# Order of the direct stores and the table stores in a relational graph layer's table stage

### What is the reference?

```python
# 12500 nodes with 64 features, 200000 edges sorted by dst, 64 relations
W = jnp.einsum('rb,bio->rio', comp, basis)
msg = x[src] * edge_weight
s = segment_sum(msg, etype * N + dst, num_segments=R * N).reshape(R, N, -1)
h = relu(jnp.einsum('rni,rio->no', s, W) + bias)
y = h + relu(x @ res_w.T + res_b)
y = (y - mean(y, axis=0)) * rsqrt(var(y, axis=0) + BN_EPS) * gamma + beta
out = layernorm(x + y, axis=-1)
```

### What does the change do?

Before, three direct stores are issued ahead of the first tile, and then each tile t is followed by direct store t + 3. After, tile 0 comes first, and then each direct store b follows tile b + 1; past the last tile the direct stores go on alone. The stores themselves, their waits and what they move are the same.

```diff
--- before.py
+++ after.py
@@ -66,7 +66,7 @@
 RING = 6
 RING_AT = 2 * ROW
 ROWS_AT = RING_AT + RING * BATCH * F
-AHEAD = 3
+BEHIND = 1
 FIRST_COLUMNS = 2 * BATCH
 BASES_TURN = 4
 LOAD_TURN = 5
@@ -327,16 +327,14 @@
                 sp.dma_start(x_direct[:, bass.ds(b * BATCH * F, BATCH * F)],
                              direct_rows[:, s, :, :].rearrange("p k f -> p (k f)")).then_inc(direct_stored[s], 16)
 
-            for b in range(AHEAD):
-                store_direct(b, b, 0)
+            store_tile(0, 0)
             with sp.Fori(0, NODE_TILES // RING) as lap:
                 for s in range(RING):
-                    store_tile(RING // 2 * lap + s // 2, s % 2)
-                    store_direct(RING * lap + s + AHEAD, (s + AHEAD) % RING, lap + (s + AHEAD) // RING)
-            for t in range(NODE_TILES // RING * RING, NODE_TILES):
-                store_tile(t // 2, t % 2)
-                store_direct(t + AHEAD, (t + AHEAD) % RING, (t + AHEAD) // RING)
-            for b in range(NODE_TILES + AHEAD, BATCHES):
+                    store_tile(RING // 2 * lap + (s + BEHIND) // 2, (s + BEHIND) % 2)
+                    store_direct(RING * lap + s, s, lap)
+            for b in range(NODE_TILES // RING * RING, BATCHES):
+                if b + BEHIND < NODE_TILES:
+                    store_tile((b + BEHIND) // 2, (b + BEHIND) % 2)
                 store_direct(b, b % RING, b // RING)
 
             table_stored(sp)
```

### What did one profiled run look like?

How to read it: one execution, slowest core, us unless ns; L and a number is a source line. 1 busy time by engine, 2 the same in 40 slices (tenths; PEclk the granted TensorE clock), 3 DMA queues, 4 the chain that set the end, 5 groups by cost and what they waited for, 6 DMA issues and landing times.

```text
span 2058.0 us, 39101 instructions
## 1 busy us (share of the span) xinstructions
PE 1582.6 (77%) x11264; PEld 1026.9 (50%) x11264; DVE 1107.8 (54%) x3162; ACT 420.7 (20%) x585; POOL 1534.8 (75%) x1597
## 2 busy tenths in 40 slices
PE   4898999999993777777677767878777778787854
PEld 2333433333331555655565556656555566565644
DVE  5756766656663554454545555444445454544447
ACT  4333333333331111111111111111111111111133
POOL 7777777777777777777777777777777777777763
PEclk8999999999997899899987998787899977878777
DMA  9999999999997122111211212121211111111101
GB/s 338 347 407 395 400 397 398 403 397 399 393 392 266 40 39 40 37 40 39 40 38 40 39 39 40 37 40 37 40 39 39 39 40 37 40 38 39 38 18 63
DMA packets 163355, 308.07 MB, mean 150 GB/s; under 512 B 38533, under 2 KB 85580, under 8 KB 162990
## 3 DMA queue, kind: packets, MB, share of 16 engines
q1 hardware_dynamic: 111969, 255.67, 32.0%
q0 software_dynamic: 50016, 51.30, 12.8%
q10 hardware_dynamic: 1338, 0.79, 0.1%
HBM read 81.84 MB, written 225.77 MB: 149 GB/s over the span
## 4 chain that ended last, share of the span: by engine, by line
POOL 52%; issue 24%; SPq 8%; DMA 6%; PE 5%; DVE 4%; ACT 0%; DVEq 0%; POOLq 0%; ACTq 0%
POOL gathered_rows L436 43%; POOL h_arena L394 10%; SPq L322 6%; DMA message_table<-y_stage 4%; SPq L327 2%; PE psum L603 1%; PE psum L537 1%; PE psum L485 1%; DMA row_index<-src_cols 1%; PE psum L486 1%; PE psum L487 1%; DVE y_stage L1042 1%; DMA gathered_rows<-message_table,row_index 1%; DVE y_stage L818 1%; PE psum L500 0%
## 5 line engine op out<-in xcount | busy, mean ns | idle before, releaser
L436 POOL DMA_INDIRECT gathered_rows<-message_table,row_index x1043 | 1004.4, 963 | 317.8 <-issue 315.4
L500 PE MATMUL psum<-y_stage,gathered_rows 128*64 128x128 f32 x2086 | 423.2, 314 | 355.1 <-DMA gathered_rows<-message_table,row_index 317.8
L394 POOL DMA_INDIRECT h_arena<-x_rows,direct_src x520 | 498.9, 959 | 158.8 <-issue 153.3
L500 PEld LDWEIGHTS psum<-y_stage,gathered_rows 128*64 128x64 f32 x2086 | 250.9, 151 | 541.4 <-DMA gathered_rows<-message_table,row_index 447.3
L690 ACT COPY y_stage<-psum 128x512 f32<-128x512 f32 x260 | 152.4, 586 | 1162.5 <-PE psum L537 609.3
L886 DVE TENSOR_TENSOR h_arena<-h_arena,psum 64x128 f32 x261 | 73.1, 280 | 540.0 <-PE psum L500 537.5
L523 PE MATMUL psum<-y_stage 128*64 128x256 f32 x2080 | 359.6, 437 | 0.0
L485 PE MATMUL psum<-w_lowhigh,x_hl 128*128 128x512 bf16 x784 | 300.4, 383 | 66.3 <-DVE x_hl L800 32.0
L818 DVE COPY y_stage<-psum 128x1024 f32<-128x1024 f32 x196 | 239.5, 1225 | 190.7 <-DMA message_table<-y_stage 122.6
L537 PE MATMUL psum<-y_stage,w_pairs 128*64 128x64 f32 x4160 | 330.8, 252 | 0.0
L537 PEld LDWEIGHTS psum<-y_stage,w_pairs 128*64 128x64 f32 x4160 | 329.2, 167 | 0.3 <-issue 0.3
(11 more groups left out here) (83 smaller groups left out, 425.9 us busy)
## 6 DMA issues: line engine op xcount, KB each, us to landing
message_table<-y_stage SPq DMA_DIRECT2D x392, 512.0 KB, 7.9
gathered_rows<-message_table,row_index POOLq DMA_INDIRECT x1043, 2.4
x_direct<-h_arena SPq DMA_DIRECT2D x104, 160.0 KB, 7.4
y_stage<-x_direct SPq DMA_DIRECT2D x260, 64.0 KB, 1.9
h_arena<-x_rows,direct_src POOLq DMA_INDIRECT x520
xT<-x2T SPq DMA_DIRECT2D x1, 6144.0 KB, 30.7
out<-y_stage SPq DMA_DIRECT2D x12, 256.0 KB, 2.0
h_arena<-basis SPq DMA_DIRECT2D x1, 2048.0 KB, 8.9
```

Source lines behind the costliest of these rows:

```text
L394: pool.indirect_dma_start(out=direct_rows[:, s, k, :], out_offset=None, in_=x_rows, in_offset=bass.IndirectOffsetOnAxis(ap=direct_src[:, t ...
L436: pool.indirect_dma_start(out=gathered_rows[0:rows, slot, :], out_offset=None, in_=table, in_offset=bass.IndirectOffsetOnAxis(ap=row_index ...
L500: last = nc.tensor.matmul(psum[0:F, q * BANK:q * BANK + width], gathered_rows[0:rows, slot, :], rhs(k, rows), start=(k == 0), stop=(k == t ...
```

### How fast was the old version?

| what | value |
|---|---|
| median of 3 runs | 2057.99 us (2055.82 to 2059.87) |
| the profiled execution | 2059.87 us, span 2058.0 us |
| PE busy | 1582.6 us (77%) |
| DVE busy | 1107.8 us (54%) |
| ACT busy | 420.7 us (20%) |
| POOL busy | 1534.8 us (75%) |
| chain that ended last, POOL | 52% of the span, L436 43%, L394 10% |
| chain that ended last, issue | 24% |
| stores of the table | 392 of 512.0 KB, 7.9 us from issue to landing |
| stores of the direct rows | 104 of 160.0 KB, 7.4 us from issue to landing |

### Faster or slower?

Run time went up by 0.96%.

The kernel after takes 2075.7 us (median of 4 runs, 2074.23 to 2080.7) beside 2056.9 us before (median of 4, 2053.77 to 2059.87): the medians differ by 18.8 us. The ratio of the runs is 1.0096, 95% interval 1.0075 to 1.0116, which is 15 to 24 us. The profiled execution of the kernel after (2086.1 us) is not one of these four, and it is the slowest of the 23 executions of this kernel.

What follows compares the result with a forecast made beforehand. The prediction took GpSimd's back-to-back direct gathers to bound the stretch where the change acts. It added 18 us of idle time to the profiled 2058 us for 2076 us, in the range 2068 to 2086, with slower at 0.93.

Steps and rivals of the forecast that it cites:

- GpSimd bounds the stage, and a delay of its last direct gather delays the end: Direct-gather stage: 520 gathers start every 1.25 us until 660.1; whatever delays the last delays the end by as much.
- The change shifts each direct store by four places, and that costs only where the slack is used up: SyncE's stores: direct store b moves from ahead of tile b-2 to behind tile b+1; six ring slots; no work removed.
- Tile 2 can't come earlier, as VectorE copies it only at 60.7: Early table tiles: VectorE copies tile 2's halves at 60.68 for 2.36 us; the direct store following it is issued at 63.93.
- One idle time of 16.5 to 20 us, from the slots of batches 7 and 8: Start of direct gathers: slots come free at 69.3 and 75.5, perhaps later, so GpSimd idles once for 16.5 to 20 us.
- Behind that the table keeps pace and asks for no more: After the first idle time: tiles come every 6.1 us against 6.24 us for five gathers, so no further wait, nothing regained.
- perhaps 3 us later: Slots of batches 7 and 8: allowance of about 3 us beyond the 69.3 and 75.5 at which they come free.
- The strongest way to the other side, stores 0 to 2 no longer holding SyncE until 39: Kernel start: tiles 0 and 1 leave sooner, the six-batch lag absorbs the rest, time stays 2058; chance of same 0.05.

### Why was the prediction right?

The main cause of the outcome is idle time of GpSimd at the start. A direct store frees a ring slot for a batch of five GpSimd gathers, and in the new order it stands four places further back among SyncE's stores of table tiles, so the slots come free too late. The kernel after is 18.8 us slower (2056.9 to 2075.7 us), and its waits for ring slots, from 45 to 110 us, sum to 19.3 us above the usual gap; the last of the 520 direct gathers starts 19.0 us later (660.1 to 679.1). 2076 us were predicted, in a range of 2068 to 2086. That the centre lies within 0.3 us of the median is luck: it was 2058 + 18, and both terms were about a microsecond off, in opposite directions (2056.9 and 18.8; the idle time itself was 19.3). Batches and direct stores count from 0 here, and direct store s frees the slot of batch s + 6.

- **GpSimd bounds the stage, and a delay of its last direct gather delays the end: right.** With the old order of stores and one added wait of 17.98 us ahead of batch 7, the last direct gather came 18.4 us late and the time rose by 18 us (11 to 25). None of it was made up in the 600 us of the stage that were left. In the other five variants the time rose by between 0.4 us more and 2.6 us less than the last direct gather was late, within the interval in all but one (7.0 us, 4.5 to 9.5, beside 9.6), so behind that stage that step holds to within 3 us. In the trace of the kernel before this could be read from gathers that start nearly always every 1.25 us (656.1 us for 520 of them, 1.26 in the mean), with hardly a wait but the 0.30 us between two.
- **The change shifts each direct store by four places, and that costs only where the slack is used up: right.** The stores, bytes and waits are the same in both orders. With the new order and a ring of eight slots in place of six, the last direct gather was 5.5 us late in place of 19.0, and the time 4.5 us above the kernel before. With direct store t right behind tile t, one place earlier than in the kernel after, it was 11.7 us late. Counted in batches between a table tile and the batch that it holds back, the kernel after has five, the variant with store t behind tile t has six, that with eight slots has seven. Their delays, 19.0, 11.7 and 5.5 us, fall by 7.3 and 6.2 us for a batch more, and a batch of five gathers takes 6.24 us.
- **Tile 2 can't come earlier, as VectorE copies it only at 60.7: right as a reading, but only half of the cause.** VectorE's reductions for the group bases stand ahead of it, from 49.68 to 58.2. With them spread over the tiles behind, and apart from the splits of x, the wait ahead of batch 7 was gone and the delay of the last direct gather fell from 19.0 to 13.5 us. Most of the rest belongs to tile 1, whose last unit leaves at 50.9 while batch 6 would start at 46.5: with direct store 0 right behind tile 0 in place of tile 1 (issued at 47.09 and not at 51.19), the wait ahead of batch 6 fell from 10.4 to 6.0 us.
- **One idle time of 16.5 to 20 us, from the slots of batches 7 and 8: right in its sum, wrong in its place.** The prediction priced batch 7 by the issue of the direct store behind tile 2 at 63.93 and a landing of 5.4 us, which gave 69.3; store 1 was issued at 65.68 and batch 7 started at 70.46, 17.7 us later than its 52.8 of before. But the time was lost in two parts: 10.4 us ahead of batch 6, which waits for tile 1 and which the prediction did not price, and 7.9 us ahead of batch 7. The sum stood because a batch's lateness counts from the undisturbed time, whatever was lost ahead of it.
- **Behind that the table keeps pace and asks for no more: this step missed, by 1.6 us.** Two more waits came, 0.77 us ahead of batch 11 and 1.44 us ahead of batch 13. Tiles did leave fast enough, six of them between the stores issued at 65.68 and 99.95, 5.7 us each. But the time from the issue of a direct store to the gather that it releases grew from 4.8 us (65.68 to 70.46) to 9.6 us (99.95 to 109.59) while the traffic grew: 135 GB/s from 56 to 66, just ahead of the first of these stores, and 400 GB/s from 96 to 106. The step took the 5.4 us of landing, a median from 55 to 100, for all, and its "perhaps 3 us later" had no row behind it.
- **The strongest way to the other side, stores 0 to 2 no longer holding SyncE until 39: did not come.** The first table store was issued at 35.90 in place of 39.75, but tile 1 was out at 50.9 in place of 52.0, since VectorE's last copy of that tile ended only at 49.65 in both kernels.
- **A rival that the prediction did not have, that only the kernel's start makes the order costly, falls too.** With the old order up to tile 47 and the new one from there, one wait of 8.39 us arose at 376, and the kernel was 7.0 us slower (4.5 to 9.5). By then the slack had grown from 8.5 to 14 us in the kernel before (from the landing of a direct store to the batch that needs its slot, at 78 and at 367 us), and the same four places cost less.

### What carries over to other kernels?

Where one engine issues two kinds of transfers in program order, each wait there is a wait for both: for every transfer moved back, find the transfer that now stands ahead of it, when that one can leave, and how many steps the ring gives before somebody needs the slot. The price is the largest lateness over all steps (time of release less time at which the undisturbed engine would arrive), not the sum of the shifts; four places of 6.24 us, 25 us, cost 19 us at the start and 8 us in the middle. Take landing times from the busy stretch, and if the engine that is held back paces its stage at a nearly fixed rate, add it to the end; here that held to within 3 us.

### What did the runs show of the hardware?

In these runs a reduction on VectorE held up GpSimd's gathers when a split of x stood right behind it, and not when a copy from PSUM did: a gather issued 0.3 us into a 2.82 us reduction took 3.61 us, and beside the same reduction with the split ahead of it 0.94 us. A split alone didn't hold one up either: in the run with the splits ahead, a gather issued at 61.48, inside a split (61.14 to 62.39), took 0.95 us. The Trainium skill says under "VectorE Performance Modes" (Advanced Engine Details and Errata) that the second SBUF port of VectorE is shared with GpSimd, so that GpSimd's instructions and VectorE's in a two-port mode block each other. The splits hold casts from SBUF to SBUF, so the long gathers could be such blocks, but the gather inside a split shows none, and why a gather was held from the start of the reduction ahead of the split these runs don't show.

The stage behind, 1,043 gathers from the table, is not quite of fixed length. First to last gather took these times, beside the mean granted clock of TensorE in the same execution:

| kernel | mean granted clock | first to last table gather, us |
|---|---|---|
| direct store t behind tile t | 0.900 | 1319.1 |
| one added wait | 0.896 | 1319.8 |
| new order from tile 48 | 0.886 | 1320.2 |
| before | 0.876 | 1321.0 |
| reductions apart from the splits | 0.872 | 1324.5 |
| reductions spread | 0.869 | 1323.8 |
| new order, eight slots | 0.863 | 1325.4 |
| after | 0.850 | 1327.3 |

But for one pair the order of this table is that of the clock and not that of the changes: three kernels with 8 to 18 us of added idle time stand at its top. The low clock isn't the change's either: over all executions its median is 0.881 for the kernel after (23) and 0.883 and 0.881 for the kernel before (15 and 13 on two chips). So the 6.3 us by which the profiled execution of after is longer in this stage go with its lower clock and are not shown to come from the change.

Whole executions show the same within one kernel. The kernel after took 2086.1 us at a clock of 0.850 and 2068.93 us at 0.896; on one chip the kernel before took 2065.51 us at 0.862 and 2057.98 us at 0.895. So a time from few runs goes with the clock that they happened to get: the four runs with the reductions spread had a median of 0.866, beside 0.883 for the kernel before. The 23 executions of the kernel after have a median of 2076.87 us, 13 to 16 us above the 2063.67 and 2060.62 us of the kernel before on the two chips of the variants, but they are not known to come from the same chips; the size of the loss rests on the four runs of each kernel that were compared (15 to 24 us) and on the 19.0 us of the last direct gather.

Between 700 and 1980 us the same stretch had PE busy for 965.41 us before and 989.81 us after, at a granted clock of 0.85 and 0.81. The gathers from the table took 969 ns in the mean after and 963 before, which over 1,043 of them is the 6.3 us; whether and how a slower TensorE lengthens them was not tried.
